# Three buffers for the slot lists' one-hot matrices, and two blocks of the shared expert one step earlier

## The diff under test

Four things are altered.

1. The one-hot matrices are held three times and not twice. `slot_is` and `s` are one buffer: GpSimd multiplies in place. VectorE waits once for each group, ahead of slot_is, until the products of group m - 3 are through. GpSimd waits for no product.
2. The clearing product stands at the end of step q = 5, not behind `units(6)`.
3. `units(0)` and `silu(0)` stand ahead of TensorE's transposes of `yn` (tile 30) and ScalarE's copies of tile 31; `gated(0)` at the end of the same step.
4. `units(1)`, `silu(1)` and `gated(1)` come one to two steps earlier, ahead of the transposes of `yn` of tile 31; `result(0)` and `shared_rows(0)` one step earlier.

```diff
-        hot = [{"r": sb(f"r_is{L}", [P, Q, P], F16), "eq": sb(f"slot_is{L}", [P, Q, SLOTS], F16),
-                "s": sb(f"s_is{L}", [P, Q, SLOTS], F16)} for L in LANES]
+        hot = [{"r": sb(f"r_is{L}", [P, Q, P], F16), "s": sb(f"slot_is{L}", [P, Q, SLOTS], F16)} for L in range(3)]
...
     def sources(e, n):
-        d = hot[n % 2]
+        d = hot[n % 3]
...
     def tensor(e):
...
+            if NT + 2 <= s < NT + 4:
+                units(e, s - NT - 2)
             for i in tile(s, 4, NT):
                 e.wait_ge(S["yn"], i + 1)
...
-            if s == NT + 2:
-                units(e, 0)
             for i in tile(s, 3, NT):
...
             if s == NT + 4:
-                units(e, 1)
-            if s == NT + 5:
                 result(e, 0)
         for q in range(EARLY, NG + 1):
             for g in tile(q, 0, NG):
                 units(e, g)
-            if q == FIRST_HOT:
-                e.wait_ge(V["zero"], 1)
-                e.matmul(psrc[:, 0:SLOTS], hot[0]["r"][:, 0], hot[0]["r"][:, 0, 0:SLOTS], start=True, stop=False,
-                         skip_group_check=True).then_inc(V["mm"], 1)
...
             for n in hot_groups(q)[1]:
                 sources(e, n)
+            if q == FIRST_HOT - 1:
+                e.wait_ge(V["zero"], 1)
+                e.matmul(psrc[:, 0:SLOTS], hot[0]["r"][:, 0], hot[0]["r"][:, 0, 0:SLOTS], start=True, stop=False,
+                         skip_group_check=True).then_inc(V["mm"], 1)
...
         def one_hot_groups(groups):
             for m in groups:
-                d, k, t = hot[m % 2], m % 2, m // 2 * Q
-                if m >= 2:
-                    e.wait_ge(V["hot"], m - 1)
-                e.tensor_tensor(d["eq"][:], bc(K["slot"], 1, Q), bc(slot[:, k, t:t + Q], 2, SLOTS),
+                d, k, t = hot[m % 3], m % 2, m // 2 * Q
+                if m >= 3:
+                    e.wait_ge(V["mm"], m - 1)
+                e.tensor_tensor(d["s"][:], bc(K["slot"], 1, Q), bc(slot[:, k, t:t + Q], 2, SLOTS),
                                 ALU.is_equal).then_inc(V["eq"], 1)
                 if m == 0:
                     e.wait_ge(V["mm"], 1)
-                if m >= 2:
-                    e.wait_ge(V["mm"], m)
                 e.tensor_tensor(d["r"][:], bc(K["row"], 1, Q), bc(row[:, k, t:t + Q], 2, P),
                                 ALU.is_equal).then_inc(V["rows"], 1)
...
-            if s == NT + 3:
-                gated(0)
-            if s == NT + 5:
-                gated(1)
+            if NT + 2 <= s < NT + 4:
+                gated(s - NT - 2)
...
     def scalar(e):
...
                 o.then_inc(S["vb"], 1)
+            if NT + 2 <= s < NT + 4:
+                silu(s - NT - 2)
             for i in tile(s, 3, NT):
...
-            if s == NT + 2:
-                silu(0)
             if s == NT + 4:
-                silu(1)
-            if s == NT + 5:
                 shared_rows(0)
...
     def gpsimd(e):
...
         for m in range(G):
-            d = hot[m % 2]
+            d = hot[m % 3]
             e.wait_ge(V["eq"], m + 1)
             if m >= 2:
-                e.wait_ge(V["mm"], m)
                 e.wait_ge(V["token"], m // 2)
-            e.tensor_tensor(d["s"][:], d["eq"][:], bc(token[:], 2, SLOTS), ALU.mult).then_inc(V["hot"], 1)
+            e.tensor_tensor(d["s"][:], d["s"][:], bc(token[:], 2, SLOTS), ALU.mult).then_inc(V["hot"], 1)
```

## The program it belongs to

```python
x = x + layernorm(window_attention(layernorm(x)))        # 4096 tokens of 256, 16 heads, windows of 64
h = layernorm(x)
scores = softmax(h @ gate_w.T)                            # 8 experts, the best 2 of a token count
y = sum_e comb[:, e] * (silu(h @ w1[e]) * (h @ w3[e])) @ w2[e]
y = y + (silu(h @ sw1) * (h @ sw3)) @ sw2                 # the shared expert, on every token
x = x + layernorm(y)
x = x + layernorm(linear_attention(layernorm(x)))         # silu(q), silu(k), causal, gated
x = x + layernorm(gated_recurrence(layernorm(x)))
```

## The kernel as it stood

| | us |
|---|---|
| median of 3 runs (1432.88 to 1436.79) | 1434.25 |
| the profiled execution | 1446.42 |
| its span, first to last instruction | 1444.6 |
| TensorE busy | 1380.6 (96%) |
| VectorE busy | 943.0 (65%) |
| ScalarE busy | 694.6 (48%) |
| GpSimd busy | 595.8 (41%) |

### One profiled run, no edit

How to read it: one execution, slowest core, us unless ns; L and a number is a source line. 1 busy time by engine, 2 the same in 40 slices (tenths; PEclk the granted TensorE clock), 3 DMA queues, 4 the chain that set the end, 5 groups by cost and what they waited for, 6 DMA issues and landing times. The chain is left out here.

```text
span 1444.6 us, 37097 instructions
## 1 busy us (share of the span) xinstructions
PE 1380.6 (96%) x13347; PEld 1157.7 (80%) x13347; DVE 943.0 (65%) x2209; ACT 694.6 (48%) x1620; POOL 595.8 (41%) x1121
## 2 busy tenths in 40 slices
PE   7999999888999999999999999998999999999995
PEld 6888887777988888888888899766777777777785
DVE  5888887465355555555555422566788878888764
ACT  4666665312444444444444332443555555555543
POOL 3665665124212121212121103544577666775433
PEclk9999999999999999999999999999999999999998
DMA  5434343352111111111111133521111121111000
GB/s 163 123 112 131 115 117 112 113 174 67 38 49 42 41 48 42 42 43 47 41 42 46 37 99 104 160 70 42 42 46 57 57 63 50 45 53 49 9 9 30
DMA packets 88723, 100.02 MB, mean 69 GB/s; under 512 B 12320, under 2 KB 75808, under 8 KB 88544
## 3 DMA queue, kind: packets, MB, share of 16 engines
q1 hardware_dynamic: 80928, 79.04, 17.6%
q0 software_dynamic: 6240, 17.05, 4.1%
q10 hardware_dynamic: 1376, 1.57, 0.3%
HBM read 63.80 MB, written 33.82 MB: 68 GB/s over the span
## 5 line engine op out<-in xcount | busy, mean ns | idle before, releaser
L1034 POOL COPY slot_idx<-source 128x1 int32<-128x1 int32 x58 | 22.7, 392 | 389.3 <-PE wa_Z L1203 374.2
L1070 PE MATMUL wa_P<-ex_xT,lane_w 128*128 128x128 f32 x1440 | 170.7, 275 | 0.0
L1212 PE MATMUL wa_Y<-w,ex_gT 128*128 x720 | 166.2, 380 | 1.5 <-DVE ex_gT L1284 0.9
L1070 PEld LDWEIGHTS wa_P<-ex_xT,lane_w 128*128 128x128 f32 x1440 | 165.7, 192 | 0.2 <-issue 0.2
L1212 PEld LDWEIGHTS wa_Y<-w,ex_gT 128*128 128x128 f32 x720 | 132.1, 190 | 18.9 <-issue 3.1
L1070 PEld LDWEIGHTS wa_qv<-ex_xT,lane_w 128*128 128x128 f32 x720 | 90.6, 191 | 17.9 <-issue 17.4
L1070 PE MATMUL wa_qv<-ex_xT,lane_w 128*128 128x128 f32 x720 | 103.6, 280 | 0.0
L1352 POOL TENSOR_SCALAR la_ln_ve<-la_ln_mv 128x1 f32<-128x1 f32 x128 | 33.6, 263 | 147.9 <-DVE la_ln_mv L1345 143.7
L1282 DVE TENSOR_TENSOR ex_gT<-ex_gT,wa_xk 128x256 f32<-128x256 f32 x60 | 25.1, 418 | 104.0 <-ACT ex_gT L1244 104.0
L1242 ACT ACTIVATE ex_gT<-wa_qv 128x256 f32<-128x256 f32 x60 | 23.1, 384 | 138.1 <-PE wa_qv L1070 136.1
L1066 ACT COPY lane_w<-w 128x1408 f32 x60 | 82.0, 1367 | 6.2 <-issue 1.0
(11 more groups left out here) (330 smaller groups left out, 3457.1 us busy)
## 6 DMA issues: line engine op xcount, KB each, us to landing
yg<-ex_yo SPq DMA_DIRECT2D x60, 128.0 KB, 1.7
w<-in_w SPq DMA_DIRECT2D x16, 384.0 KB
w<-in_w SPq DMA_DIRECT2D x16, 352.0 KB, 3.1
w<-in_w SPq DMA_DIRECT2D x16, 320.0 KB, 4.1
wa_xa<-in_x SPq DMA_DIRECT2D x32, 128.0 KB, 2.1
x<-wa_xo SPq DMA_DIRECT2D x32, 128.0 KB, 1.7
xn<-wa_xn SPq DMA_DIRECT2D x32, 128.0 KB, 2.0
xn1T<-wa_x1T SPq DMA_DIRECT2D x32, 128.0 KB, 2.3
```

What stands on the lines that cost most here:

```text
L1070: o = e.matmul(out, lane_w[:, i % 2, k, at:at + P], B[i % 2]["xT"][:, k, :], start=(k == 0), stop=(k == KC - 1))
L1212: o = e.matmul(yb[:, 0:C], gT[:, k, :], w2[:, bass.ds(KF * y + k, 1), :], start=(k == 0), stop=(k == KF - 1))
```

## Measured

New time over old: 0.9932, so faster.

The changed kernel takes 1425.15 us by the median of its runs (1424.57 to 1425.78), the kernel before 1433.86: ratio 0.9932, interval 0.9916 to 0.9948. It is 8.7 us faster; 1426.5 was forecast, in a range of 1421.5 to 1432.

What follows compares the result with a forecast made beforehand. TensorE, with the least slack, was taken as the bound, so savings ahead of the lists reach the end. Tail 2.44 plus lists 5.7 less clock 0.3 gave 7.8 us: 1434.25 to 1426.5, range 1421.5 to 1432.

Steps and rivals of the forecast that it cites:

- The first units: End of first stage: `units(0)` fills TensorE's 2.56 us idle after tile 29's projection, starting 2.80 us earlier; `silu(0)`, `gated(0)` covered.
- The last tile's chain: End of first stage: tile 31's projection comes 0.65 us later, but its norm is applied sooner and `units(2)` starts 2.44 earlier.
- The clock: TensorE's half clock around `units(2)`: comes sooner in a longer thin stretch; taken as -0.3 us, bounds +1.4 to 2-3 lost.
- 3 to 5 us: Sign that the forecast holds: a stretch at half clock of this length around `units(2)`.
- over 7: Sign that the forecast is wrong: a half clock lasting more than 7 us.
- The lists: TensorE's stops between big products at the list products shrink from 10.86 to 4.95 us; gain 5.7, bounds 3.4 to 7.8.
- the turns of VectorE and GpSimd: At the lists: both lock one port pair to SBUF, so a group costs 1.38 us together, not VectorE's 0.94.
- The sum: Whole kernel: 2.44 + 5.7 - 0.3 = 7.8 us faster, median 1434.25 to 1426.5; by the parts' bounds 1422.6 to 1430.5.
- Head start only: Rival, chance 0.12: the lists gain only 3.4 us, TensorE waiting at every stop as now; 1428.7 us.
- Tail eaten by the clock: Rival, chance 0.12: the thin stretch at the first stage's end costs what the tail gains; 5.7 + 0, 1428.5 us.
- Given back later: Rival, chance 0.11: behind the lists, gathers, weights or later blocks wait for a transfer starting no earlier; 1430.5 to 1431.5 us.
- Slower by the clock: Rival, chance 0.05: TensorE stays at 1.2 GHz from its thin stretch, some 18 us at half rate; at 24 us, 1437.

Runs made afterwards that it cites:

- `tail_only`: The changed kernel with two buffers and the late clearing product put back, both blocks of the tail's edit kept; ratio 0.9971 to the kernel before, median 1431.69 us.
- `before_filled`: The kernel before with twelve extra 128x128 products, results unused, in the three waits of its long first stop; median 1433.51 us, ratio 0.9988.
- `lists_only`: Three buffers and the early clearing product, with the tail of the first stage as in the kernel before; ratio 0.9944 to the kernel before.
- the best version: Changed kernel with tail idle times filled, ScalarE multiplying for GpSimd, `owners` behind `gated(8)`, second units and first result at their old place; 1420.6 us, ratio 0.9894.

## Afterwards

### Why the prediction was right, step by step

*The first units.* Forecast 2.80 earlier, measured 2.96 (3.83 against 0.87 behind the projection's start), with `silu(0)` and `gated(0)` under cover. Right.

*The last tile's chain.* Forecast: projection 0.65 later, `units(2)` 2.44 earlier. Measured: 17.13 against 16.55, 0.58 later; and 29.46 - 26.86 = 2.60 earlier where the clock is kept up. Right. That the second move brings nothing of its own (26.86 with it, 26.61 without) I had not seen: the forecast priced both moves together. What `result(0)` out of the way gives back, `units(1)` ahead of the last projection had taken.

*The clock.* Forecast -0.3, measured -0.76: against the kernel with its idle times filled, the changed kernel loses 0.78 in D1 and 1.40 in D2, and the kernel before had lost 1.42 in D2. The half clock lasts 6.83 us and catches the small products of the last tile as well. The sign was right, the size too small, inside the bounds given. Of the signs named ahead, "3 to 5 us" failed, and "over 7", which was to mean wrong, was missed by 0.2 only. That -0.76 and not more came out is in part luck. Where the half clock falls, and how long it lasts, differs between executions, and with the same tail `tail_only` lost about 1.7 more to it than the kernel before. The traces, with all half clock between the projection of tile 29 and the gathered rows:

| trace | D1 | D2 | sum | at half clock, from:to |
|---|---|---|---|---|
| kernel before, first | 29.46 | 75.99 | 105.45 | 273.33:276.74 |
| kernel before, second | 30.71 | 77.29 | 108.00 | 260.65:264.06, 315.26:322.09 |
| kernel before, long stop filled | 30.74 | 74.57 | 105.31 | 260.54:263.95 |
| buffers alone | 32.83 | 73.39 | 106.22 | 248.98:252.39, 262.63:266.04, 276.28:279.69 |
| clearing product alone | 29.44 | 74.04 | 103.48 | 273.75:277.16 |
| only the lists | 30.72 | 68.88 | 99.60 | 260.67:264.09 |
| only the tail | 27.39 | 79.73 | 107.12 | 269.38:276.21, 313.75:320.58 |
| changed kernel | 27.64 | 70.28 | 97.92 | 268.85:275.68 |
| changed kernel, tail filled | 26.86 | 68.88 | 95.74 | none |

*The lists.* Forecast 5.7, measured 5.69 with the clock out. Each stop came as worked out: 0.5, 1.76 and 0.40 were forecast, and 0.39, 1.74 and 0.39 measured, with 0.03 for the clearing product at its new place. The wait inside the tenth units came out at 0.47, where 0.4 was forecast. The distance of two groups stayed at 1.39, for the reason given; without the turns of VectorE and GpSimd 1.3 to 2.1 more were forecast, and ScalarE in GpSimd's place gave 2.05.

*The sum.* 2.44 + 5.7 - 0.3 = 7.8 forecast; 7.53 between the marks of the two traces. The medians are 8.7 apart, with an interval of 7.5 to 12.0. The likely rest is a term that I hadn't got: in part of its executions the kernel before falls to half clock in the long first stop, for 2.6 us. The first trace, on which the forecast rests, happened to be one without it; its own half clock, ahead of `units(2)`, costs about as much (1.42) as that ahead of `units(1)` in the second (1.25), so that one is no further term. `before_filled` supports the term of the long stop: its median is 2.3 below that of the kernel before with nothing else changed, though its ratio, 0.9988, shows less (0.3 to 3.3 us). That the median came out as near as 1425.15 to the forecast 1426.5 depends on how many of the kernel before's runs fell into its higher group, which the forecast did not know of.

*The profile used.* The forecast took its differences from an execution that was 12 us above the median, and rightly used them only as differences: those 12 us lay behind the stretches that the change touches. What made that execution slow there stays open.

*The rivals.* Head start only: refuted by `lists_only`. Tail eaten by the clock: 0.76 of 2.60 in the changed kernel's trace, about 1.7 of it in that of `tail_only`. Given back later: no, 1079.99 behind the lists against 1081.18. Slower by the clock: 6.83 us at half rate, not 18.

### What to carry to other kernels

Count a stop of TensorE twice: its waiting, and what the products behind it cost if the clock falls, which differs from one execution to the next; products of no use, placed in idle times that the trace shows, took that cost away (2.18 us in the changed kernel) and, in the best version, left five times within 0.4 us, where the 19 of the kernel before beside it span 7.4. A further buffer helps only those waits in which the producer has time to get ahead; where two producers hold one another up the pace stays (1.38 us a group), and moving the work of one to an engine that does not slow the other (0.94 with ScalarE) does what the buffer could not. And when a move brings two shifts at once, price them apart: here the second half of the tail's edit was worth nothing that could be measured. Compare distances between two marks only with the place of each stretch at half clock beside them: it can move from one side of a mark to the other.

### What the runs showed of the hardware

All ten traces whose tail was not filled have one to three stretches at half clock in it, 3.4 or 6.8 us long, at another place from kernel to kernel and from one execution of the kernel before to the next; none of the four filled ones has any. What went ahead was often no long silence: 2.15 us idle and small transposes in the changed kernel, and in the kernel before three waits of 0.9 to 1.1 with half precision products between, which did it in one execution and not in the other. A pause of 2.56 us between full products did not in the kernel before, and in the other late-`units(0)` traces but one; in that of the buffers alone half clock began 1.3 us behind the pause's end, and the two groups there took 2.60 and 2.91 and not 1.89. No run tells what decides it. VectorE's comparison of two operands in SBUF, the on-chip memory, and GpSimd's multiplication there hold one another up: the first takes 0.43 alone and 0.85 beside the other, the second 0.63 alone and 1.01. ScalarE's multiplication beside the same comparison does not lengthen it (0.43).
